# A four-layer graph network: two-signed attention maps, both radial layers in one turn, longer node pipelines

**Trace summary.** The page is one execution under the profiler, slowest core; times in us unless marked ns, Lnnn a source line. Parts: engine busy times, 40 slices in busy tenths (PEclk is TensorE's granted clock), DMA queues, the critical chain, the costliest instruction groups (busy, mean ns, idle before and its releaser), DMA issues. The chain is left out here.

```text
span 19569.2 us, 415386 instructions
## 1 busy us (share of the span) xinstructions
PE 15639.5 (80%) x97095; PEld 12292.9 (63%) x97095; DVE 15901.4 (81%) x38186; ACT 10336.5 (53%) x26565; POOL 13623.9 (70%) x13326
## 2 busy tenths in 40 slices
PE   4899977799999999998665656668888888888766
PEld 2555545677777777777345555446666666776644
DVE  8788873799999999999567777468889999998744
ACT  0544433466666666665245555346666666666523
POOL 0677767777777777775467777668888888888632
PEclk9899998999999999999877777889999999999988
DMA  0599973433333333333268888334333333333311
GB/s 35 162 262 259 261 209 86 87 95 94 93 95 94 95 93 94 95 95 85 54 173 240 242 240 241 83 85 105 103 105 105 105 106 105 104 106 105 86 37 34
DMA packets 2142677, 2421.96 MB, mean 124 GB/s; under 512 B 311378, under 2 KB 1680438, under 8 KB 2142070
## 3 DMA queue, kind: packets, MB, share of 16 engines
q1 hardware_dynamic: 1621878, 1379.54, 22.9%
q0 software_dynamic: 520576, 1040.31, 22.5%
HBM read 1623.88 MB, written 794.75 MB: 124 GB/s over the span
## 5 line engine op out<-in xcount | busy, mean ns | idle before, releaser
L642 POOL DMA_INDIRECT edge_row<-table_src,setup_src_cols x3136 | 3437.1, 1096 | 956.0 <-issue 853.3
L1067 POOL DMA_INDIRECT edge_row<-table_src,setup_src_cols x3136 | 3257.4, 1039 | 1164.2 <-issue 851.9
L1067 POOL DMA_INDIRECT edge_row<-table_dst,setup_dst_cols x3136 | 3191.8, 1018 | 955.6 <-issue 952.3
L689 PE MATMUL edge_ps_a<-edge_msg,edge_same 128*128 128x384 f32 (+1 forms) x6272 | 1980.6, 446 | 1085.0 <-DVE edge_msg L812 774.6
L689 PEld LDWEIGHTS edge_ps_a<-edge_msg,edge_same 128*128 128x128 f32 x6272 | 1196.1, 223 | 1724.1 <-issue 1024.2
L1077 POOL TENSOR_TENSOR edge_m<-edge_row 128x640 f32<-128x640 f32 x784 | 1386.9, 1769 | 424.9 <-issue 398.1
L718 ACT COPY edge_out<-edge_ps_a 128x384 f32<-128x384 f32 (+1 forms) x2352 | 1051.6, 462 | 939.6 <-PE edge_ps_a L689 935.4
L1354 ACT COPY edge_out<-edge_ring 128x328 f32<-128x328 f32 (+1 forms) x1568 | 679.1, 433 | 1132.7 <-PE edge_ring L1213 1047.0
L1224 PE MATMUL edge_ps_v<-edge_w_v,edge_x2t 128*128 128x64 f32 x6272 | 1225.2, 277 | 20.1 <-DVE edge_msg L1563 20.0
L1225 PE MATMUL edge_ps_v<-edge_w_v,edge_x3t 128*128 128x64 f32 x6272 | 1226.0, 278 | 0.0
L1118 PE MATMUL edge_ring<-setup_ident,edge_x 128*128 128x128 f32 x6272 | 971.4, 278 | 314.6 <-ACT edge_x1t L1302 298.3
(11 more groups left out here) (398 smaller groups left out, 47995.9 us busy)
## 6 DMA issues: line engine op xcount, KB each, us to landing
edge_dst_b<-in_dst_rows SPq DMA_DIRECT2D x1568, 256.0 KB, 3.8
edge_rows<-edge_out SPq DMA_DIRECT2D x784, 384.0 KB
edge_rows<-edge_out SPq DMA_DIRECT2D x392, 352.0 KB
edge_rows<-edge_out SPq DMA_DIRECT2D x392, 336.0 KB, 4.4
edge_rows<-edge_out SPq DMA_DIRECT2D x392, 320.0 KB, 4.0
edge_row<-table_src,setup_src_cols POOLq DMA_INDIRECT x6272, 4.7
edge_feat<-in_ea_rows SPq DMA_DIRECT2D x392, 130.0 KB
edge_pen<-resets SPq DMA_DIRECT2D x3136, 16.1 KB
```

The source lines that it names most:

```text
L642: pool.indirect_dma_start(row[:, p, g, :], None, e.tsrc[layer], bass.IndirectOffsetOnAxis(ap=e.src[:, t:t + 1], axis=0))\
L689: mm = nc.tensor.matmul(ps_a[:, bank, 0:MW], same[:, b, g], msg[:, b, g], start=True, stop=True)
L1067: pool.indirect_dma_start(row[:, b, k, g, :], None, table, bass.IndirectOffsetOnAxis(ap=cols[:, t:t + 1], axis=0))\
```

**Starting point.**

- median of three runs: 19595.47 us (19561.97 to 19621.26)
- the profiled execution, and its span: 19571.93 us, 19569.2 us
- busy over the span: TensorE 15639.5, VectorE 15901.4, GpSimd 13623.9, ScalarE 10336.5 us
- layer 1 edge phase, 5000 to 6000 us: 69 rounds
- layer 3 edge phase, 14000 to 15000 us: 71 rounds
- node phase behind layer 0, 2900 to 3000 us: 15 tiles
- node phase behind layer 1, 9500 to 9800 us: 51 tiles
- node phase behind layer 2, 12400 to 12800 us: 77 tiles
- node phase behind layer 3, 18700 to 19500 us: 86 tiles

**Reference program.**

```python
# layer 1, per edge
w1 = rbf @ W_rbf
m1_s, m1_v = _cg_tp(msg_s, msg_v, y0, y1, w1[:, :CS], ...)   # w * s * y0, w * v * y0, dot, cross
a = (m1_s @ W_alpha).reshape(e, H, AS_)
a = jnp.where(a > 0, a, 0.2 * a)
a = jnp.sum(a * alpha_dot, axis=-1, keepdims=True)
# layer 3, per edge
h = jax.nn.silu(_ln(edge_scalars @ rw1 + rb1, rg1, rbe1))
h = jax.nn.silu(_ln(h @ rw2 + rb2, rg2, rbe2))
w = h @ rw3 + roff
```

**Patch.** Layer 1: the attention map has 128 output rows, the map and its negative, so that one rectifier on ScalarE makes both signs and the head weights carry the slopes 1 and -0.2; the VectorE instruction behind it is gone. The product of the radial weights with y0 moves from VectorE to ScalarE, as four activations per round. Layer 3: one stage per turn handles the first radial layer of round q and the second of round q - 2, side by side in one instruction each, except for the two last products; the Identity activation is written back into its PSUM bank. Node phases: the joined sums, the shifts and the transposed rows get two buffers, several stages move one or more turns later, the two powers of phases 1 and 3 become one, their shifts move from GpSimd to VectorE, and the multiplications of zeros stay only in phases 1 and 3.

```diff
 # layer 1
-                af(bend[0:C0, :], ps_l[0:C0, :], ACT.Relu)
+                af(bend[:, :], ps_l[:, :], ACT.Relu)
-                mm(ps_l[0:C0, :], w_al[:, :], x1t[:, :], start=True, stop=True)
+                mm(ps_l[0:P if L1 else C0, :], w_al[:, :], x1t[:, :], start=True, stop=True)
+                link(ts(w_al[:, C0:2 * C0], w_al[:, 0:C0], -1.0, None, ALU.mult))
+                link(ts(w_ad[C0:P, :], w_ad[C0:P, :], -0.2, None, ALU.mult))
+                for g in range(G):
+                    ins = af(wy[:, g, :], ps_w[:, g, 0:96], ACT.Identity, scale=y0s[:, bass.ds(r * G + g, 1)])
-                    done(tt(wy[:, :, :], ps_w[:, :, 0:96],
-                            e.ea4[:, bass.ds(r * G, G), 0:1].to_broadcast([P, G, 96]), ALU.mult))
-            rounds(dve, [(joint, LJ), (product_a, LP), (bends, LT), (product_b, LP), (second, LT), (shifts, LT)]
+            rounds(dve, [(joint, LJ), (product_a, LP), (product_b, LP), (second, LT), (shifts, LT)]
 # layer 3
+                done(nc.vector.tensor_reduce(ve[:, k0:k1, :], sq[:, k0:k1, :, :], AX.X, ALU.add))
+                wait(dve, VZ, q, "ss")
+                done(ts(ve[:, k0:k1, :], ve[:, k0:k1, :], 1.0 / C0, EPS, ALU.mult, ALU.add))
+                af(th[0:rows, :], ring[1][0:rows, :], ACT.Tanh, scale=gbh[0:rows, 0:1], bias=gbh[0:rows, 1:2])
+                af(ring[1][0:rows, :], ring[1][0:rows, :], ACT.Identity, scale=gb[0:rows, 0:1], bias=gb[0:rows, 1:2])
+                    stt(out=(h2t if k else h1t)[half, b], in0=th[half, :], scalar=1.0, in1=ring[1][half, :],
-                   [(scaled(0), 1), (scaled(1), 3), (product_a, LP), (joint, LJ), (bends, LT), (product_b, LP),
-                    (hidden(0), 1), (hidden(1), 3), (variance(0), 0), (variance(1), 2), (shifts, LT)], S)
+                   [(scaled, 1), (product_a, LP), (joint, LJ), (bends, LT), (product_b, LP),
+                    (hidden, 1), (variance, 0), (shifts, LT)], S, ...
 # node phases: TensorE, ScalarE, VectorE
-            rounds(pe, ([(turn_tot, lag_s)] if join else []) + ([(turn_h, lag_t)] if opens else []) +
-                   ([(turn_f1, lag_x + 4), (turn_n2, lag_x + 2)] if ffn else []) +
-                   ([(join_maps, lag_x)] if join else []) + ([(tables, lag_t + 1)] if opens else []) +
-                   ([(ffn2, lag_x + 5), (ffn1, lag_x + 3)] if ffn else []) + ([(warm, 0)] if join else []), NT, RB)
+            rounds(pe, ([(turn_f1, lag_x + 6)] if ffn else []) + ([(turn_tot, lag_s + 1)] if join else []) +
+                   ([(turn_h, lag_t)] if opens else []) + ([(turn_n2, lag_x + 2)] if ffn else []) +
+                   ([(join_maps, lag_j)] if join else []) + ([(tables, lag_t + 1)] if opens else []) +
+                   ([(ffn1, lag_x + 3), (ffn2, lag_x + 7)] if ffn else []) +
+                   ([(warm, 0)] if join and inner else []), NT, RB)
-                   ([(gates, lag_x + 3), (norm2, lag_x + 1)] if ffn else []), NT, RB)
+                   ([(gates, lag_x + 4), (norm2, lag_x + 1)] if ffn else []), NT, RB)
-            rounds(dve, ([(ffn_gate, lag_x + 4), (ffn_out, lag_x + 6)] if ffn else []) +
-                   ([(totals, lag_s)] if join else []) + ([(factors, lag_f)] if join and H else []) +
-                   ([(inner_stats, lag_h)] if inner else []) + ([(join_x, lag_x)] if join else []) +
+            rounds(dve, ([(ffn_out, lag_x + 8), (ffn_gate, lag_x + 5)] if ffn else []) +
+                   ([(store_tables, lag_t + 3)] if opens and OT.names else []) +
+                   ([(factors, lag_f)] if join and H else []) + ([(totals, lag_s)] if join else []) +
+                   ([(join_x, lag_x)] if join else []) +
+                   ([(shift, lag_x + 1), (inner_shift, lag_h + 1), (inner_stats, lag_h)] if inner else []) +
+                   ([(stats, lag_x)] if opens else []), NT, RB)
```

More of the change, by code:

```diff
@@ L68, in wait, with rounds @@
     eng.wait_ge(steps.sem, steps.at(r, name))
-def rounds(eng, stages, total, turns=2):
+def rounds(eng, stages, total, turns=2, extra=((), 0)):
     lag = max(l for _, l in stages)
+    longer, more = extra
     def turn(i, par, k):
         for fn, l in stages:
-            if not isinstance(i, int) or 0 <= i - l < total:
+            if not isinstance(i, int) or 0 <= i - l < total + (more if fn in longer else 0):
                 fn(i - l, (par - l) % turns, k + (par - l) // turns)
@@ L1119, in turn_x, with z @@
                     t.then_inc(steps.sem, 1)
-            def z(k):
-                def fn(r, b, n):
+            def z(q, b, n):
+                k0, k1 = layers(q)
+                if not early(q, 1):
+                    wait(pe, VN, q - 1, "zn")
+                for k in range(k0, k1):
                     if k == 0:
@@ L1125, in fn, with zt @@
                     else:
[L1126 to L1133, removed]
+                        wait(pe, VH[0], q - 2, "h")
                     pe.nop(nofuse=True)
                     for g in range(G):
-                        lhs = feat[:, b, g * P:(g + 1) * P] if k == 0 else h1t[:, g * P:(g + 1) * P]
+                        lhs = (h1t if k else feat)[:, b, g * P:(g + 1) * P]
                         t = mm(ps_n[:, 256 * k + C0 * g:256 * k + C0 * (g + 1)], lhs, (w2 if k else w1)[:, :],
                                start=True, stop=True)
[L1139 to L1155, removed]
+                t.then_inc(PZ_.sem, 1)
+            def zt(q, b, n):
+                if not early(q, 4):
+                    wait(pe, AT, q - 4, "x2")
+                else:
+                    if q >= 1:
+                        wait(pe, VH[0], q - 1, "h")
+                    if q >= 3:
+                        wait(pe, VH[1], q - 3, "h")
+                wait(pe, VN, q, "zn")
+                pe.nop(nofuse=True)
+                _, k1 = layers(q)
+                for g in range(G):
+                    t = tp(ring[1][0:C0 * k1, P * g:P * (g + 1)],
+                           zn[:, g, 0:k1, :].rearrange("p k c -> p (k c)"), e.ident[:, :])
+                t.then_inc(PT.sem, 1)
             def weights(r, b, n):
@@ L1204, in sums @@
                         wait(pe, *((AJ, r - 1, "hi") if last(r) else (AZ, r + 1, "x3" if k else "x2")))
-                    elif not last(r, 3 if k else 5):
-                        wait(pe, AH[k], r + (3 if k else 5), "th")
+                    elif k and not last(r, 3):
+                        if not last(r, 5):
+                            wait(pe, VH[0], r + 5, "h")
+                        wait(pe, VH[1], r + 3, "h")
                     elif not last(r):
-                        wait(pe, AT, r + 1, "x3" if k else "x2")
+                        wait(pe, AT, r + 1, "x2" if k else "x3")
                     else:
                         wait(pe, AJ, r - 1, name)
-                    bank = ring[k if L1 else 1 - k]
+                    bank = ring[k]
                     for g in range(2):
@@ L1264, in _ @@
                         (weights, LW), (maps2, LE), (ex, LE)] if L1 else
-                   [(weights, LW), (ex, LE), (turn, LT), (maps_al, LT), (zt(0), 1), (zt(1), 3), (maps_at, LT),
-                    (z(0), 0), (z(1), 2), (maps_sv, LT), (sums, LJ)], S)
+                   [(weights, LW), (ex, LE), (turn, LT), (maps_al, LT), (zt, 1), (maps_at, LT),
+                    (z, 0), (maps_sv, LT), (sums, LJ)], S, extra=((zt, z), 2) if not L1 else ((), 0))
         @block.scalar
@@ L1274, in _, with squares, silu @@
             act.wait_ge(prepped, 1)
[L1276 to L1296, removed]
+            def squares(q, b, n):
+                k0, k1 = layers(q)
+                wait(act, PZ_, q, "z")
+                if not early(q, 1):
+                    wait(act, VZ, q - 1, "ss")
+                af(sq[:, k0:k1, :, :].rearrange("p k g c -> p (k g c)"), ps_n[:, 256 * k0:256 * k1], ACT.Square)\
+                    .then_inc(AQ.sem, 1)
+            def silu(q, b, n):
+                rows = C0 * layers(q)[1]
+                wait(act, PT, q, "zt")
+                if not early(q, 1):
+                    wait(act, VH[0], q - 1 if not isinstance(q, int) or q <= S else S - 1, "h")
+                if not early(q, 3):
+                    wait(act, VH[1], q - 3, "h")
+                act.nop(nofuse=True)
+                af(th[0:rows, :], ring[1][0:rows, :], ACT.Tanh, scale=gbh[0:rows, 0:1], bias=gbh[0:rows, 1:2])\
+                    .then_inc(AH.sem, 1)
+                wait(act, AH, q, "th")
+                act.nop(nofuse=True)
+                af(ring[1][0:rows, :], ring[1][0:rows, :], ACT.Identity, scale=gb[0:rows, 0:1], bias=gb[0:rows, 1:2])\
+                    .then_inc(AH.sem, 1)
             def copy_x(psteps, steps, r, outs, bank):
@@ L1355, in joint, with weights @@
                         .then_inc(AJ.sem, 1)
+            def weights(r, b, n):
+                wait(act, PW, r, "w")
+                if not early(r, 1):
+                    wait(act, VP, r - 1, "vs")
+                act.nop(nofuse=True)
```

(29 more changed lines are left out.)

318 lines of the change are left out of this document (168 added, 150 removed).

**Estimate beforehand.** Layer 1 was taken as bound by full VectorE and TensorE, layer 3 by a cycle through all engines. Terms of 140, 550, 250 and 200 us make 1140 off 19595, some lost to new waits: 18,540 us, range 18,200 to 18,980.

**Effect.** The kernel now needs 3.6% less time.

The changed kernel takes 18920.48 us (median of three runs, 18855.07 to 18922.43) against 19595.47 us: a ratio of 0.9638, with a 95% interval of 0.9624 to 0.9653, or 675 us less. By stages, the gain is not where the three parts of the change would put it.

| stage | before us | after us | difference | forecast |
|---|---|---|---|---|
| setup and first node phase | 700 | 697 | -3 | 0 |
| edges of layer 0 | 2171 | 2151 | -20 | 0 |
| node phase behind layer 0 | 665 | 542 | -123 | part of -200 |
| edges of layer 1 | 5826 | 5596 | -230 | -140 |
| node phase behind layer 1 | 603 | 515 | -88 | part of -200 |

A forecast was written before the change was run, and what follows sets the result against it.

The forecast's parts named there:

- Layer 1, forecast 140 us less: Edges of layer 1: VectorE and TensorE both full, most of VectorE's 1.2 us not returned; 0.35 us per round, 140 us.
- Layer 3, forecast 550 us less: Edges of layer 3: no engine full, a cycle through all sets the 14.1 us round; shortening it gives 550 us.
- a cycle through VectorE's row sums and scans: Layer 3: VectorE's product to scans, ScalarE's exponential, TensorE's transposes and map in sequence set the 14.1 us round.
- The 1.4 us per round: Layer 3: taken off the cycle by making one row sum and one tiny add instead of two of each.
- The tiny add: Layer 3, behind each row sum: 797 ns for four numbers per partition, part of it a stall beside GpSimd's powers.
- The last node phase, forecast 250 us less: Engines follow one another; stages turns apart and no multiplications of zeros take a tile from 9.3 to 6.7 us.
- The other three joining phases, forecast 200 us less: Node phases at 5.2 to 6.7 us per tile: each loses some 0.7 us by GpSimd's shorter list or looser order.
- The way to a slower kernel: Layer 3's held bank costs 2 us per round, TensorE's lower clock eats node gains; near 19,900 us, chance of slower 0.03.

**Why the prediction came out as it did.**

The kernel got 675 us faster, to 18920 us, where 18,540 was predicted. The main cause is that the four joining node phases lost 682 us. For the two where TensorE's multiplications of zeros were dropped (behind layers 1 and 3, 473 us of it) a run shows that dropping them is not what gives it: without them, and with nothing else changed, those two phases together took 70 us more. So it comes from their stages, which stand further apart in turns, and from the second buffers. For the other two (209 us) the cause is argued and not shown. Layer 1 gave 230 us. Layer 3, which was to give the most, lost 296 us: its round was not limited by what the merge of the radial layers took away, and the merge made TensorE's clock fall more often.

*Layer 1, forecast 140 us less, measured 230.* The thought was that TensorE, busy 924 us of 1000 and waiting for two transposed copies besides, could hardly go faster when VectorE lost 1.2 us per round. The direction held, and TensorE's wait for the first copy stayed (0.39 and 0.40 us per round). The size was off: rounds at full clock went from 14.42 to 13.88 us, 0.54 us and not 0.35. Of that, 0.21 us is TensorE's wait ahead of the map to the heads, which ended with VectorE's instruction behind the rectifier (14.6 us over 69 rounds) and is gone with it; the prediction left it out. And TensorE's busy time was taken as its floor, which it isn't: it fell from 924.4 / 69 = 13.4 to 938.3 / 72 = 13.0 us per round, though no TensorE work was taken away and two weight loads per round grew in width.

*Layer 3, forecast 550 us less, measured 296 more.* The step that failed is that a cycle through VectorE's row sums and scans sets the round, shown by TensorE's wait for the exponential. The wait was there, but the profile gives it to ScalarE's exponential, and it was read through to VectorE. In order of time VectorE had the argument ready 0.9 us before ScalarE took it up: ScalarE was making the mask of equal destinations. With the mask moved ahead of the copies of the joined sums, TensorE's wait for the exponential fell from 1.06 to 0.20 us per round. With the change, rounds at full clock took 13.87 us for 13.93. The 1.4 us per round were over-sized too. Of rounds that the half clock had not just disturbed, the kernel before with the mask moved took 14.13 us and the changed kernel with the mask moved and the wait ahead of the heads filled took 13.45: there the merge is worth 0.68 us, and 0.10 us with the mask where it was (13.96 and 13.86).

*The tiny add* behind each row sum, four numbers per partition at a mean of 797 ns, was put down in part to a stall beside GpSimd's powers. In 14000 to 15000 us of the kernel before, 95 of 140 took 169 to 171 ns, among them ten beside a power alone; the other 45 ran beside GpSimd's sum of the gathered rows, took 1.46 to 2.18 us, and ended 33 to 39 ns behind it. So its price was the sum's, and one add less per round does not do away with it.

*The clock in layer 3, not in the sum at all.* In the forecast the clock could fall only where the zeros went away. It fell where no zeros had ever been. Between the map of the scalars and the map to the heads TensorE made eight half-width transposes of the radial layers, 1.06 us; merged, they are four and take 0.66 us, and TensorE waits there 1.03 us per round for 0.68. In layer 3 its time at half clock went from 201 to 937 us, and the rounds that this touched cost 320 us more. With only that wait filled by products that nobody needs, the stage lost 357 us and the kernel 367, to 18553.96 us, and the clock there rose from 0.92 to 0.99. With the wait for the exponential filled instead the clock stayed low (0.90) and the kernel took 18958.72 us.

*The last node phase, forecast 250 us less, measured 385.* The reading, engines that follow one another in each turn, held. The size was off: 6.7 us per tile was forecast and 5.6 measured, with VectorE busy 158 us of 200 where it had been 94. Leaving out the zeros was counted as part of the gain; with that alone the phase took 79 us more, with the clock at 0.67 for 0.84.

*The other three joining phases, forecast 200 us less, measured 297.* The direction held and 0.7 us per tile were 1.0.

*The way to a slower kernel* named the bank that layer 3 holds until VectorE's two products, as a cycle of its own at 2 us per round. The trace of the changed kernel doesn't show it: rounds at full clock did not grow, and TensorE's idle time in layer 3 goes to three other waits, for the exponential, for the heads' input and for the first transposed copy (71.0, 69.3 and 26.7 us of 1000).

That 18920 us came out inside the stated range is in part luck: layer 3 fell 846 us short of its forecast, and layer 1 and the node phases gave 322 us more than theirs.

**What to carry to other kernels.**

When an in-order engine is named as the releaser of a wait, look in order of time at what it did just before: its own earlier stage, not its input, may be the last thing, and then work taken off the input's engine buys nothing. Moving that stage into the engine's idle time was one line here, and gave 167 us once the clock was held (18553.96 to 18386.48 us). When work is taken off TensorE, look at the waits that it had filled, compare the granted clock of the stage, and count rounds at either level apart: a mean hides that rounds at full clock are as fast as ever. Rounds just behind a slow one are no measure of the steady round either, perhaps because the other engines catch up meanwhile: 12.90 us there, 13.45 in long undisturbed stretches. Filler paid here only in the wait that the falls of the clock follow, and leaving filler out cost time while the pipeline around it stood still in turns.

**What the runs showed of the hardware that was not expected.**

A wait of about 1 us, once per round of 14 us, in an engine that is busy over 80% of the time, decided between a granted clock of 0.92 and 0.99. The Trainium skill, "TensorE: Matmul & The Clock Gate", Part 1, says that the gate is set "based on how busy the PE has been recently"; the traces agree, as the lower clock went with the place of the idle time and not with its sum (in rounds at full clock 1.90 us idle at 0.90, 1.95 us idle at 0.99). Less idle time can even go with a worse clock: with the mask moved, TensorE idled 1.60 us per full-clock round for 2.59, and its time at half clock in layer 3 rose from 937 to 1617 us. Why it rose, with the wait ahead of the heads unchanged, no run here shows.

A VectorE instruction on eight numbers per partition took 1.56 us beside a GpSimd sum of 1.55 us that began 0.03 us before it, and both ended within 0.04 us. Without the sum beside it it took 170 to 173 ns (22 of 67 in 14000 to 15000 us). In the kernel before, on four numbers:

```profile
14494.01 0.17 DVE L1470 TENSOR_SCALAR edge_ve<-edge_ve 128x4 f32<-128x4 f32 x1
14494.57 2.17 DVE L1470 TENSOR_SCALAR edge_ve<-edge_ve 128x4 f32<-128x4 f32 x1
14495.16 1.55 POOL L1077 TENSOR_TENSOR edge_m<-edge_row 128x640 f32<-128x640 f32 x1
```

The Trainium skill, "SBUF — State Buffer", section "SBUF: two separate sides", says that GpSimd and certain kinds of VectorE instruction take a shared pair of ports as an exclusive lock for a whole instruction. The traces agree in that the small instruction ended with the large one, 33 to 42 ns behind it, each of the 90 times that they met in these two stretches; that this instruction is of a kind that takes the lock, no run here tested. How often they meet changes with the schedule: the mean of this add is 409 ns in the changed kernel and 1598 ns with the mask first and the heads' wait filled.

GpSimd's power costs by the number: 1049 ns for four per partition, 1666 ns for eight. Two instructions made one saved 0.43 us per round, not a whole one.
